# Gate weights of a mixture-of-experts pass: spread over the partitions by step-0 DMAs instead of one-hot bf16 matmuls

### What does this kernel compute?

```python
def _L1_ffn_ref(x, gate_w, gate_b, W1, b1, W2, b2):
    xf = x.reshape(-1, Dd)
    logits = xf @ gate_w + gate_b                      # 8 logits per token
    probs = jax.nn.softmax(logits, axis=-1)
    top2_vals, top2_idx = jax.lax.top_k(probs, 2)
    cw = jnp.zeros((N, Ee), dtype=xf.dtype).at[jnp.arange(N)[:, None], top2_idx].add(top2_vals)

    def step(acc, params):
        w1, bb1, w2, bb2, we = params
        h = jax.nn.gelu(xf @ w1 + bb1, approximate=False)   # 64 -> 128
        y = h @ w2 + bb2                                    # 128 -> 64
        return (acc + we[:, None] * y, None)
    out, _ = jax.lax.scan(step, jnp.zeros_like(xf), (W1, b1, W2, b2, cw.T))
```

### What does the change do?

The gate weights stay fp32. DVE writes them in one layout `g_w[token, expert, half, pair]`, one transposing matmul puts the 32 rows of 128 tokens into `misc`, and ACT copies them once to `g_rows`. SyncE stores these 16 KB to a DRAM scratch `g_dram`, waits for the store, and loads from it: four spreads per block (two experts each) from one DRAM row with a partition step of 0 into `gates[128, ...]`, 512 KB each, and one 16 KB load `gt_f` for the bias matmul. DVE multiplies by `gates` in SBUF. Each spread has one buffer, and so waits until the block before has used it. The gate's logits, exponentials and transposes are moved one or two steps earlier in their queues, and the transposes of the output get a PSUM bank of their own, where `gb_ps` was. The constants for the one-hot matrix and its bf16 cast are gone.

```diff
-        T_AT, L_AT, O_AT, W_AT = 0, 2, 5, 7
+        T_AT, L_AT, O_AT, W_AT = 0, 1, 4, 5
...
+            def spread_gates(c, i):
+
+                wait(sp, s_hg, (c - 1) * E + 2 * i + 2)
+                src = g_dram[c:c + 1, 2 * i * BT:2 * (i + 1) * BT].to_broadcast([EH, 2 * BT])
+                sp.dma_start(gates[:, i].rearrange("p e h t -> p (e h t)"), src).then_inc(s_gld[i], 16)
+
+            for c in range(NTB + 1):
+                if c < NTB:
+                    sp.wait_ge(s_wc, c + 1)
+                    sp.dma_start(g_dram[c].rearrange("(r t) -> r t", t=TP), g_rows[:]).then_inc(s_gst, 16)
+                    sp.wait_ge(s_gst, 16 * (c + 1))
+                    spread_gates(c, 0)
+                    wait(sp, s_moe, E * (c - 1))
+                    sp.dma_start(gt_f[:, c % 2], g_dram[c].rearrange("(e t) -> e t", t=BT)).then_inc(s_gf[c % 2], 16)
+                    spread_gates(c, 1)
+                    spread_gates(c, 2)
+                if c >= 2:
+                    store_out(c - 2)
+                if c < NTB:
+                    spread_gates(c, 3)
...
-            def gate_broadcast(k):
-                c, e = divmod(k, E)
-                n = halves(c) * pairs(c) * TP
-                if e == 0:
-                    pe.wait_ge(s_wc, 2 * c + 2)
...
-                wait(pe, s_hg, k - 1)
-                mm(gb_ps[:, k % 2, 0:n], one_of_b[0:24, e, :], gt_b[0:24, c % 2, 0:n]).then_inc(s_gb, 1)
...
-                    mm(moe_ps[0:C, 0:n], w_2b[0:24, :], gt_f[0:24, c % 2, 0:n], True, False)
+                    pe.wait_ge(s_gf[c % 2], 16 * (c // 2 + 1))
+                    mm(moe_ps[0:C, 0:n], w_2b[:], gt_f[:, c % 2, 0:n], True, False)
...
             def gate_transposes(c):
                 pe.wait_ge(s_w, GWS * (c + 1))
-                wait(pe, s_o, c - 1)
-                for l in range(columns(c)):
-                    i = mm(misc[0:32, place(l):place(l) + TP], g_b[:, l].rearrange("p s e -> p (s e)"), ident_b[:])
-                i.then_inc(s_wt, 1)
+                mm(misc[0:4 * E, 0:TP], g_w[:].rearrange("p e h j -> p (e h j)"), ident[:]).then_inc(s_wt, 1)
...
-                A(gt_b[:, c % 2, 0:n], misc[0:32, 0:n], ACT.Copy).then_inc(s_wc, 1)
-                A(gt_f[:, c % 2, 0:n], misc[0:32, 0:n], ACT.Copy).then_inc(s_wc, 1)
+                A(g_rows[:], misc[0:4 * E, 0:TP], ACT.Copy).then_inc(s_wc, 1)
...
-                V.tensor_tensor(g_w[:, 0:n], g_p[:, 0:n], g_sel[:, p, 0:n * E].rearrange("p (l e) -> p l e", e=E), ALU.mult).then_inc(s_w, 1)
...
+                for l, at in enumerate(by_place):
+                    i = V.tensor_tensor(to[:, at:at + 1], g_p[:, l:l + 1], sel[:, l:l + 1], ALU.mult)
+                i.then_inc(s_w, 1)
...
-                dve.wait_ge(s_gb, k + 1)
+                dve.wait_ge(s_gld[e // 2], 16 * (c + 1))
                 v = he[:, e, 0:halves(c), 0:n]
-                V.tensor_tensor(v, v, gb_ps[:, k % 2, 0:halves(c) * n].rearrange("p (h t) -> p h t", h=halves(c)), ALU.mult).then_inc(s_hg, 1)
+                V.tensor_tensor(v, v, gates[:, e // 2, e % 2, 0:halves(c), 0:n], ALU.mult).then_inc(s_hg, 1)
...
-                    if e == 2 and c + 1 < NTB:
+                    if e == 1 and c + 1 < NTB:
                         gate_first(c + 1)
-                    if e == 4 and c + 1 < NTB:
+                    if e == 3 and c + 1 < NTB:
                         gate_second(c + 1)
```

More of the change, by code:

```diff
@@ L107, in const_tables @@
         "c_two_ident": np.concatenate([np.eye(C, dtype=np.float32)] * 2),
-        "c_one_of": np.repeat(np.concatenate([np.eye(E, dtype=np.float32)] * 3 + [np.zeros((E, E), np.float32)])[:, :, None], TP,
-                              axis=2).reshape(32, E * TP),
         "c_iota_y": np.broadcast_to(np.arange(RY, dtype=np.float32), (128, RY)).copy(),
@@ L959, in _, with token_stage @@
             collect(GROUPS - 1, tile_number(NBLK - 1, G, 0) + 2)
-def token_stage(nc, d, samp_dram, out, sem, tokens_in):
+def token_stage(nc, d, samp_dram, g_dram, out, sem, tokens_in):
     with ExitStack() as ctx:
@@ L977, in token_stage @@
         w_2 = sb("w_2", [EH, E, C])
[L978 to L981, removed]
+        w_2b = sb("w_2b", [E, C])
         two_ident = sb("two_ident", [TP, C])
@@ L1024, in token_stage @@
         g_p = sb("g_p", [TP, NT, E])
[L1025 to L1029, removed]
+        g_w = sb("g_w", [TP, E, 2, 2])
+        g_rows = sb("g_rows", [4 * E, TP])
+        gt_f = sb("gt_f", [E, 2, BT])
+        gates = sb("gates", [EH, E // 2, 2, 2, 2 * TP])
         he = sb("he", [EH, E, 2, 2 * TP])
@@ L1046, in token_stage @@
         fc_c = ctx.enter_context(nc.psum_tensor("fc_c", [128, 2, 2, 512], F32))
-        gb_ps = ctx.enter_context(nc.psum_tensor("gb_ps", [128, 2, 512], F32))
+        out_ps = ctx.enter_context(nc.psum_tensor("out_ps", [128, 512], F32))
+        unused_ps = ctx.enter_context(nc.psum_tensor("unused_ps", [128, 512], F32))
         moe_ps = ctx.enter_context(nc.psum_tensor("moe_ps", [128, 512], F32))
@@ L1097, in token_stage @@
         s_w = sem("gate_weight_step")
-        s_gs = sem("gate_weight_middle")
         s_fc = sem("hidden_filled")
@@ L1101, in token_stage @@
         s_moe = sem("moe_filled")
-        s_gb = sem("gate_broadcast")
+        s_gst = sem("gates_stored")
+        s_gf = [sem(f"gate_rows_loaded{i}") for i in range(2)]
+        s_gld = [sem(f"gates_spread{i}") for i in range(E // 2)]
         s_hg = sem("hidden_gated")
@@ L1113, in token_stage @@
         LATE = ((lower, "c_lower"), (split, "c_split"), (slot, "c_slot"), (w_v, "w_v"), (w_gate, "w_gate"), (b_gate, "b_gate"), (w_1, "w_1"), (w_1b, "w_1b"),
-                (w_2, "w_2"), (w_2b, "w_2b"), (one_of, "c_one_of"), (two_ident, "c_two_ident"))
+                (w_2, "w_2"), (w_2b, "w_2b"), (two_ident, "c_two_ident"))
         CONSTS, LATE_CONSTS = 16 * len(tokens_in.weights), 16 * len(LATE)
@@ L1120, in token_stage @@
         GATES = 8
-        GWS = 7
-        T_AT, L_AT, O_AT, W_AT = 0, 2, 5, 7
+        GWS = 4
+        T_AT, L_AT, O_AT, W_AT = 0, 1, 4, 5
         def pairs(c):
@@ L1136, in _, with store_out @@
                 sp.dma_start(flat(dst[:]), d[name]).then_inc(s_late, 16)
-            for c in range(NTB):
+            def store_out(c):
                 m, n = rows_of(c), columns(c)
@@ L1140, in _ @@
                 sp.dma_start(of_tile(of, c), o_sb[0:m, c % 2, 0:n]).then_inc(s_st[c % 2], 16)
+            def spread_gates(c, i):
[16 more added lines that the diff above has]
+                    spread_gates(c, 3)
+            store_out(NTB - 1)
+            for i in range(E // 2):
+                sp.wait_ge(s_gld[i], 16 * NTB)
             for k in range(2):
@@ L1269, in c_transposes @@
                     pe.wait_ge(s_kqc, NG)
-                wait(pe, s_wc, 2 * c)
+                wait(pe, s_wc, c)
                 for j in range(pairs(c)):
@@ L1325, in gate_transposes @@
                 pe.wait_ge(s_w, GWS * (c + 1))
-                wait(pe, s_o, c - 1)
-                for l in range(columns(c)):
-                    i = mm(misc[0:32, place(l):place(l) + TP], g_b[:, l].rearrange("p s e -> p (s e)"), ident_b[:])
-                i.then_inc(s_wt, 1)
+                mm(misc[0:4 * E, 0:TP], g_w[:].rearrange("p e h j -> p (e h j)"), ident[:]).then_inc(s_wt, 1)
             def out_transposes(c):
                 pe.wait_ge(s_mo, c + 1)
-                if c + 2 < NTB:
-                    pe.wait_ge(s_gl, c + 3)
+                wait(pe, s_o, c)
+                if c == 0:
+                    pe.wait_ge(s_y, NU)
                 for l in range(columns(c)):
-                    i = mm(misc[:, l * C:(l + 1) * C], mo[:, place(l):place(l) + TP], two_ident[:])
+                    i = mm(out_ps[:, l * C:(l + 1) * C], mo[:, place(l):place(l) + TP], two_ident[:])
                 i.then_inc(s_ot, 1)
@@ L1374, in _ @@
                         hidden(c, e // 2)
-                    if 0 <= k - 1 < NTB * E:
-                        gate_broadcast(k - 1)
                     if e == T_AT and c + 1 < NTB:
@@ L1456, in gate_copies @@
             def gate_copies(c):
-                n = halves(c) * pairs(c) * TP
                 act.wait_ge(s_wt, c + 1)
-                wait(act, s_gb, E * (c - 1))
-                wait(act, s_moe, E * (c - 1))
-                A(gt_b[:, c % 2, 0:n], misc[0:32, 0:n], ACT.Copy).then_inc(s_wc, 1)
-                A(gt_f[:, c % 2, 0:n], misc[0:32, 0:n], ACT.Copy).then_inc(s_wc, 1)
+                wait(act, s_gst, 16 * c)
+                A(g_rows[:], misc[0:4 * E, 0:TP], ACT.Copy).then_inc(s_wc, 1)
             def moe_copy(c):
@@ L1500, in _ @@
                         hidden_gelu(c * E + e)
-                    if e == T_AT + 1 and c + 1 < NTB:
+                    if e == T_AT and c + 1 < NTB:
                         c_copy(c + 1)
@@ L1504, in _ @@
                         moe_copy(c - 1)
-                    if e == L_AT + 2 and c + 1 < NTB:
+                    if e == 3 and c + 1 < NTB:
```

(20 more changed lines are left out.)

### What did one profiled run look like?

The page is one execution under the profiler, slowest core; times in us unless marked ns, Lnnn a source line. Parts: engine busy times, 40 slices in busy tenths (PEclk is TensorE's granted clock), DMA queues, the critical chain, the costliest instruction groups (busy, mean ns, idle before and its releaser), DMA issues. The chain is left out here.

```text
span 1376.1 us, 26121 instructions; the slowest of 8 cores (1365.1 to 1376.1 us)
## 1 busy us (share of the span) xinstructions
PE 1231.9 (90%) x9236; PEld 995.6 (72%) x9236; DVE 1145.2 (83%) x4099; ACT 1045.5 (76%) x1094; POOL 704.7 (51%) x871
## 2 busy tenths in 40 slices
PE   5799889899989899989999999999676999959998
PEld 3788888888889898989998989999565333323433
DVE  7699998999989998999999989999664778875653
ACT  3798898898889889898988789899233777734553
POOL 2899987877777754555454555555244323310000
PEclk9999999999999999999999999999785999987998
DMA  1899999999999999999999898999100000000000
GB/s 38 195 220 220 221 249 222 216 225 215 232 216 228 213 223 220 229 216 227 229 227 205 195 234 232 235 236 251 48 1 1 1 1 1 1 1 0 8 9 9
DMA packets 63594, 211.53 MB, mean 154 GB/s; under 512 B 23625, under 2 KB 25539, under 8 KB 63459
## 3 DMA queue, kind: packets, MB, share of 16 engines
q1 hardware_dynamic: 63464, 209.87, 64.9%
HBM read 206.43 MB, written 3.41 MB: 152 GB/s over the span
## 5 line engine op out<-in xcount | busy, mean ns | idle before, releaser
L509 PE MATMUL t_ps<-tab,hx 112*124 112x116 f32 (+1 forms) x7200 | 842.9, 277 | 66.8 <-DVE acc L834 50.2
L509 PEld LDWEIGHTS t_ps<-tab,hx 112*124 112x124 f32 (+1 forms) x7200 | 812.9, 190 | 105.0 <-DVE acc L834 83.4
L834 DVE CUSTOM_DVE_ANT_0 t_ps<-t_ps,hy 124x261 f32<-124x261 f32 (+1 forms) x1600 | 637.4, 461 | 57.9 <-PE t_ps L509 57.3
L618 ACT ACTIVATE ab<-ab,hat_bias 112x1488 f32<-112x1488 f32 (+1 forms) x336 | 462.2, 1406 | 67.5 <-DMA ab<-px_dram 66.7
L875 POOL TENSOR_TENSOR dy<-iota_y,py 128x522 f32<-128x522 f32 x224 | 221.0, 987 | 299.3 <-DVE hx L791 299.2
L834 DVE DVE_READ_ACCUMULATOR2_ANT acc<- 124x1 f32 (+1 forms) x1600 | 226.1, 141 | 0.0
L899 POOL TENSOR_TENSOR hy<-dy,mask 128x522 f32<-128x522 f32 x224 | 213.5, 974 | 11.5 <-ACT dy L612 8.5
L791 DVE TENSOR_SCALAR hx<-ab 112x1488 f32<-112x1488 f32 (+1 forms) x224 | 209.2, 934 | 10.2 <-ACT ab L618 9.9
L626 ACT ACTIVATE hx<-ab 112x1488 f32<-112x1488 f32 (+1 forms) x112 | 146.8, 1311 | 7.9 <-PE t_ps L509 7.6
L1391 ACT ACTIVATE e<-s_ps 128x1024 f32<-128x1024 f32 x98 | 95.0, 1021 | 42.1 <-PE s_ps L1147 42.0
L608 ACT ACTIVATE dy<-dy 128x1044 f32<-128x1044 f32 (+1 forms) x112 | 108.4, 968 | 9.2 <-POOL dy L875 9.2
(11 more groups left out here) (171 smaller groups left out, 955.6 us busy)
## 6 DMA issues: line engine op xcount, KB each, us to landing
ab<-px_dram SPq DMA_DIRECT2D x192, 651.0 KB, 8.4
ab<-px_dram SPq DMA_DIRECT2D x144, 504.0 KB, 7.9
px_dram<-px_raw SPq DMA_DIRECT2D x4, 279.0 KB
x_in<-in_x_dram SPq DMA_DIRECT2D x6, 128.0 KB, 9.3
s_in<-samp_dram SPq DMA_DIRECT2D x6, 128.0 KB, 9.9
out_dram<-o_sb SPq DMA_DIRECT2D x6, 128.0 KB, 2.0
px_dram<-px_raw SPq DMA_DIRECT2D x3, 216.0 KB
w<-in_w_dram SPq DMA_DIRECT2D x1, 512.0 KB
```

Of the source, the lines that this page charges most:

```text
L509: i = nc.tensor.matmul(t_ps[0:m, n % 2, p, 0:YC], hx[:, g % 2, first:first + m], tab[:, g * YC:(g + 1) * YC], start=True, stop=True)
L618: nc.scalar.activation(v, v, ACT.Abs, bias=hat_bias[:, 0:1]).then_inc(s_ab, 1)
L834: i = V.tensor_tensor_reduce(out=tv, in0=tv, in1=hy[0:m, g % 2, l], scale=1.0, scalar=0.0, op0=ALU.mult, op1=ALU.add, accum_out=acc[0:m, g ...
```

### How fast was the old version?

| | before |
|---|---|
| median of 3 runs | 1374.75 us (1374.49 to 1434.04) |
| profiled execution | 1377.92 us; span of the slowest core 1376.1 us |
| spans of the 8 cores | 1365.1 to 1376.1 us |
| busy, whole span | PE 1231.9 us (90%), DVE 1145.2 (83%), ACT 1045.5 (76%), POOL 704.7 (51%) |
| busy, 1290 to 1310 us | PE 19.54 us of 20, DVE 12.97, ACT 9.90 |
| DMA moved | 211.53 MB, 154 GB/s over the span; next to nothing after the convolution |

### What was predicted before the run?

TensorE, busy 19.54 of 20 us, was taken to bound the last pass; -15 (full blocks), -2 (short last block), -3 (first block) and +2.5 (exposed DMA chain) gave -17.5 us, 1357 us, range 1349 to 1367.

### Faster or slower?

The edit saved 1.6% of the run time.

| | before | after |
|---|---|---|
| median | 1376.96 us (4 runs) | 1353.32 us (1352.2 to 1355.15, 4 runs) |
| ratio after / before, fast runs | | 0.9841, 95% interval 0.9814 to 0.9868 |
| profiled span, slowest core | 1376.1 us (core 3) | 1353.4 us (core 4) |
| start of the last pass in that core | 1229.97 us | 1232.45 us |
| last pass, start to end, mean of 8 cores | 141.7 us | 118.8 us |

The change is 1.6% faster. Of the four runs before, the one of 1434.04 us was a slow one, and the ratio leaves it out; the other three took 1374.49, 1374.75 and 1379.17 us. The last pass starts here with the first `misc<-ident,xn` matmul. Its start scatters from 1225.6 to 1231.5 us over the cores before and from 1224.8 to 1232.5 us after, with the same mean (1228.2 and 1228.4), so the pass is compared from its own start.

A forecast was written before the change was run, and what follows sets the result against it.

The forecast's parts named there:

- the gate transposes: TensorE's queue, each block: four gate transposes become one, about 0.25 us more saved.
- the two ends: Last pass, first and short last blocks: -3 and -2 us from matmuls removed, +2.5 us from the exposed DMA chain.
- Own time of the one-hot matmuls: TensorE's queue: one gb_ps matmul per expert removed, 0.32 us each, 2.6 us per block of eight.
- the first part: Slow-clock first block: some 0.5 us saved per matmul, at most 4 (-3 in the sum); DMA chain adds 2.5.
- the middle: From 1258 us on: 5.3 full blocks, each falling from 18.9 to 16.1 us, -15 us.
- the end: Short last block: removed matmuls save 8 x 0.22 us, -2 us.
- The DMA chain: Before each block's first gated product: store 2 us, spread 4.3 us; hidden in steady state, 1 to 4 us lost in first block.
- the bias load: First block: TensorE's bias matmul, at 1247.5 us before, waits for the last gate load; part of 1 to 4 us lost.
- The rival: Last pass: late spreads keep the clock at half level two more blocks, 16 us each: 1389 us; over 2% slower, chance 0.04.
- its first step: Opening claim of the slower case, last pass: waits for late spreads thin TensorE's work.

### Why was the prediction right, and where its terms were off?

The forecast was 1357 us with a range of 1349 to 1367, within 2% of before; measured were 1353.3 us and a ratio of 0.984. Direction, size and main mechanism held. One term was missing (neighbouring experts that run side by side), one saved nothing (the gate transposes), one wait grew unforeseen, and the two ends came out better than forecast. Luck helped: a full block was to fall by 2.8 us (2.56 for the one-hot matmuls, 0.25 for the transposes) and fell by 3.26 (2.53 + 1.0 - 0.27); so the missing 1.0 us was in part made up for by two errors of the other sign.

**Main cause: work taken out of TensorE's queue.** Eight one-hot bf16 matmuls left each full block (512 tokens, eight experts), and with them gone two experts' matmuls came to run side by side. TensorE was busy 19.54 of 20 us in the steady state, and a full block went from 18.87 to 15.61 us. With one bf16 matmul of the old size, on constant data, put back ahead of each expert, and all else of the change kept, the block was 18.83 us and the kernel 1379.8 us beside 1376.2 us for the one before: the whole gain was gone, with the DMAs, the new PSUM bank and the earlier gate work still there.

**Own time of the one-hot matmuls: right.** The forecast said 0.32 us each, 2.6 us per block; the ones put back cost 0.316 us each (0.31 to 0.32 from start to start).

**The missed term: two experts side by side.** The forecast took every expert's matmul pair at 1.00 us of queue, before and after. In the changed kernel the experts' matmuls issued at steps 6 and 7 became neighbours, and as they write different column halves of `moe_ps`, their four matmuls take 1.01 us instead of 2.0. With two of the bf16 matmuls put back at every second step, so that these two experts stayed neighbours, the block was 17.75 us against 18.83 with one at each step. With all experts in one column half the same four took 1.86 us and the block 16.25 us. With the kernel before, its one-hot matmuls kept and its experts issued two by two, the block fell to 14.38 us and the time to 1345.9 us (1376.6 for the kernel before beside it), more than the whole change gave. The Trainium skill ("TensorE: Matmul & The Clock Gate", Part 3: Packing small matmuls — row/col tiling) says that small matmuls placed on different tiles of the array, row-wise or column-wise, run concurrently; the traces agree for halves of 64 columns, with 1.01 us in two halves against 1.86 us in one. A block of the change is 18.87 - 2.53 - 1.0 + 0.27 = 15.61, the last term being the idle time ahead of the bias matmul, which waits for ACT's copy of the block before (`mo`, which must leave `moe_ps` first) and grew from 0.46 to 0.73 us, as one of the eight one-hot matmuls had stood in that wait. Before and after:

```profile
1269.36 0.39 PE L1147 MATMUL gb_ps<-gt_b,one_of_b 24*128 24x512 bf16 x1
1270.20 1.04 PE L1147 MATMUL moe_ps<-gt_f,w_2b 24*64 24x512 f32 x2 [0.46 <-ACT mo L1391]
```

```profile
1266.85 0.60 ACT L1396 ACTIVATE mo<-moe_ps 128x512 f32<-128x512 f32 x1 [0.30 <-PE moe_ps L1167]
1267.55 1.04 PE L1167 MATMUL moe_ps<-gt_f,w_2b 8*64 8x512 f32 x2 [0.73 <-issue]
```

**Gate transposes: wrong, 0.25 us forecast, nothing found.** Four bf16 matmuls became one fp32 transpose, which is issued as two matmuls. Before, the four held the queue from 1279.64 to 1279.95; after, the two from 1272.62 to 1272.95:

```profile
1279.64 0.38 PE L1147 MATMUL misc<-ident_b,g_b 128*32 128x128 bf16 x4
1279.95 1.07 PE L1147 MATMUL moe_ps<-he,w 128*64 128x512 f32 x2
```

```profile
1272.62 0.41 PE L1167 MATMUL misc<-ident,g_w 128*32 128x128 f32 x2
1272.95 1.07 PE L1167 MATMUL moe_ps<-he,w 128*64 128x512 f32 x2
```

**Middle and ends.** Step 6 of the first full block and of the last full block cut the pass in three. In the slowest core before:

```profile
1258.05 1.13 PE L1147 MATMUL fc_c<-nt_c,w 64*128 64x256 f32 x8
...
1354.83 1.13 PE L1147 MATMUL fc_c<-nt_c,w 64*128 64x256 f32 x8
```

and after:

```profile
1258.34 1.14 PE L1167 MATMUL fc_c<-nt_c,w 64*128 64x256 f32 x8
...
1335.54 1.14 PE L1167 MATMUL fc_c<-nt_c,w 64*128 64x256 f32 x8
...
1347.96 1.80 PE L1167 MATMUL moe_ps<-he,w 128*64 128x128 f32 x10
```

With the starts of the pass (1229.97 and 1232.45 us) and the spans: first part 28.1 us before and 25.9 after, -2.2; five blocks 96.8 and 77.2, -19.6; the end 21.3 and 17.9, -3.4. Together -25.2. The forecast had about -0.5 for the first part (3 less, 2.5 more), -15 for the middle and -2 for the end. Of the middle's 19.6, five times 3.26 is 16.3. The other 3.3 are two stretches at the half clock level, from about 1309.3 and 1329.7 us on, that this core had before and the slowest core after had not: each added 1.64 us (1308.92 to 1312.63, where the same work took 2.07 us a block earlier). The forecast had no term for them, so in this core a seventh of the fall from 1376.1 to 1353.4 us is luck. At the start, the casts and the split that left DVE's chain brought the first matmul of the experts' hidden layer 0.64 us forward (9.12 us after the start of the pass, 9.76 before), which the forecast left out. At the end, where the forecast took off 8 x 0.22 us, the last row shows five experts as neighbours, ten matmuls in 1.8 us at the half clock level.

**The DMA chain: right in place, near in size.** This is the store of the gates to DRAM and the spreads behind it. The forecast hid it in the steady state, had the first product 2.4 us later and lost 1 to 4 us. With no gate DMAs at all a block took 15.66 us, so the DMAs were hidden there, as forecast; the first product came 1.3 to 4.0 us later than before over the cores; and without the DMAs the pass was 2.0 us shorter, first and last block together. A spread landed in 6.0 us (4.2 to 7.5) where the forecast had 4.3; three or four of them stand in the queue at once. The forecast had TensorE wait for the bias load in the first block; there it waited for the first product instead (0.83 us in the slowest core). In the last block it did wait for that load, 1.21 us: issued right behind a spread of 512 KB, the 16 KB took 5.03 us to land, and the slowest core's chain of work that ended last runs over it:

```profile
1337.02 5.03 DMA gt_f<-g_dram
```

Issuing it ahead of the spread was not tried.

**The rival: its first step happened in three cores, at a tenth of its price.** The forecast's way to a slower time was late spreads thinning TensorE's work and a granted clock at the half level for two more blocks, 32 us. In three cores after, TensorE idled for DVE's first product, which waited for its spread (0.83, 1.89 and 3.95 us); the product came 15.96 us or more after the start of the pass, the clock came to the full level, to stay, after 24.8 to 25.8 us, and the pass took 119.6 to 121.0 us. In the other five the product came within 15.34 us, the clock was at the full level after 21.4 to 22.0 us, and the pass took 117.0 to 118.8 us. So late spreads go with some 3 us of half clock, not 32; that they cause it was not tested. Before, four cores reached the full level after 25.6 to 28.2 us; the other four had it for 3.5 us early, fell back and had it again from 20 to 22 us on. So the change did not bring the full clock later on the whole, and all eight cores after stood at 1.00 from 1264 to 1325 us. The clearest case is core 2: it was at the full level early, idled 3.95 us and fell back for some 10 us; its PE timeline and its busy time by stretch after:

```profile
1242.43 1.13 PE L1167 MATMUL fc_c<-nt_c,w 64*128 64x256 f32 x8
1247.52 1.11 PE L1167 MATMUL moe_ps<-gt_f,w_2b 8*64 8x512 f32 x1 [3.95 <-DVE he L1664]
...
1245.00:1250.00 5.00, 2.48 (x3) 0.57 (x4) 3.06 (x9) 1.55 (x3) 0.00 (x0) 0.50 0.95 366
1250.00:1255.00 5.00, 5.00 (x12) 1.47 (x10) 4.16 (x15) 2.51 (x3) 0.00 (x0) 0.52 0.00 0
1255.00:1260.00 5.00, 5.00 (x29) 2.41 (x28) 2.15 (x5) 1.92 (x4) 0.00 (x0) 1.00 0.37 91
```

Of those four cores before that had the full level early, two (passes of 137.3 and 137.4 us) had no lower clock in mid-pass; the mean was 141.7. After, core 2's pass is 119.6 us against a mean of 118.8: it gains nothing from its early clock. How much that is, no run separates; the core was not the slowest.

**Left open.** Before, five of the eight cores had a mean granted clock of 0.96 to 0.98 between 1262 and 1350 us: it fell to the half level for some 3.5 us, once or twice. In the slowest, five-microsecond means fell to 0.75 around 1310 us after TensorE had been busy 4.5 to 5.0 of every 5 us, and one block took 20.52 us. After, no core had this in mid-pass. This is a part of why the slowest core's pass shrank by 25.2 us and the mean by 22.9. Four cores had it with one matmul put back at each step (blocks of 18.83 us) and five with two at every second step (17.75 us), but none with all experts in one column half, and none of the kernel before with its experts in pairs, where TensorE was busy all the time; why, no run settles.

### What carries over to other kernels?

When a matmul writes 64 of the 128 columns, look at what stands next to it in the queue: two of them on different column halves cost as much as one here, but not with a full-width matmul between them. No duration in the profile shows which it is: a row of two and a row of four both read 1.07 or 1.08 us. Read the queue's cost from starts with the row's count beside it (x4 in 1.01 us, x2 in 1.00 us), and when operations leave a queue, ask which ones become neighbours. A DRAM round trip with a partition step of 0 moved 2 MB per 15.6 us block at no cost in time while it had a block's time to land, and cost about 2 us at the two ends where it had not.

### What did the runs show of the hardware that I had not expected?

- Four fp32 matmuls of 128x64 by 128x512, two in each column half, took the queue 1.01 us when adjacent, 1.86 us when all wrote one half, and 2.0 us when the two pairs were kept apart (1.00 us each).
- A bf16 matmul of 24x128 by 24x512 took 0.31 to 0.32 us when it stood alone between other matmuls and 0.27 us as one of two in a row. The Trainium skill ("TensorEngine Tiling (Array Packing)", Key Properties) says that a change of the tiling mode drains TensorE; the 0.05 us fits that, but no run here separates it from other costs of the switch.
- Taking 14 MB of spreads out of the pass changed a full block from 15.61 to 15.66 us, and DVE's product of 128x512 took 688 ns with them and 687 without.
